# A decoder layer on eight cores: constants loaded two at a time, first positions found early, a GpSimd product cut by tokens

### What is the reference?

```python
x = x + self_attention(layernorm(x))       # 16 heads, relative positions
x = x + cross_attention(layernorm(x), ctx, mask)
# experts, x_norm from x
q = (x_norm @ wq).reshape(B, T, HEADS, 2, DIM_KEY)
sim = einsum('bthpd,hkpd->pbthk', q, keys)           # 64 keys a side
s1, i1 = top_k(sim[0], 16);  s2, i2 = top_k(sim[1], 16)
all_scores = s1[..., :, None] + s2[..., None, :]
final_scores, pk = top_k(all_scores, 16)
hidden = gelu(einsum(x_norm, expert_down[final_idx])) * relu(final_scores)
out = einsum(hidden, expert_up[final_idx])
```

### Which lines change?

Three edits. The constants are no longer issued together at head 2 but two at a time from head 5 to head 11, behind that head's loads. In the expert stage the positions of the first ten of sixteen groups (and the taking out of what was found) of tile t+1 are done right after its best keys, ahead of `one_hots(t)`; the remaining six stay where they were, and `total(t - 2)` moves to the head of tile t. In the last tile the ten groups are done too, on what is left there from that tile, and nothing reads them. GpSimd's product is cut into 8 pieces of 16 tokens by all 32 columns, each waiting for one copy, in place of 4 pieces of 8 columns by all tokens that wait for all copies; Gelu of the next tile and `result` wait for all of them.

```diff
-                if h == 2:
-                    prefetch(sp)
                 if h >= 3:
                     sp.wait_ge(even_ready, (h - 2) * QTILES)
                     load_qk(sp, h - 1)
+                if h >= 5:
+                    prefetch(sp, slice(2 * (h - 5), 2 * (h - 4)))
...
-def positions_of_best(nc, top, topi, sim):
-    for g in range(GS):
+def positions_of_best(nc, top, topi, sim, groups=range(GS)):
+    for g in groups:
...
+        EARLY = 10
...
-                    if t < QTILES - 1 and c % (NC // NG) == 0:
-                        pe.wait_ge(gw_ready, t * NG + c // (NC // NG) + 1)
+                    if t < QTILES - 1 and c == 0:
+                        pe.wait_ge(gw_ready, (t + 1) * NW)
...
-                if t > 0 and g % (NH // NG) == 0:
-                    act.wait_ge(gw_ready, (t - 1) * NG + g // (NH // NG) + 1)
+                if t > 0 and g == 0:
+                    act.wait_ge(gw_ready, t * NW)
...
-                    then(positions_of_best(nc, top, topi, sim), carry=True)
+                    then(positions_of_best(nc, top, topi, sim, range(EARLY, GS)), carry=True)
...
             for t in range(QTILES):
+                if t >= 2:
+                    total(t - 2)
                 positions(t)
...
                 if t + 1 < QTILES:
                     first_keys(t + 1)
-                if t >= 2:
-                    total(t - 2)
+                positions_of_best(nc, top, topi, sim, range(EARLY))
                 one_hots(t)
...
-                pool.wait_ge(w_copied, t * NW + NW)
-                for n in range(NG):
-                    cols = slice(n * (NC // NG), (n + 1) * (NC // NG))
-                    nc.gpsimd.tensor_tensor(wd[:, cols, :], gel[:, cols, :], wd[:, cols, :], ALU.mult).then_inc(gw_ready, 1)
+                for g in range(NW):
+                    pool.wait_ge(w_copied, t * NW + g + 1)
+                    toks = slice(g * P // NW, (g + 1) * P // NW)
+                    nc.gpsimd.tensor_tensor(wd[:, :, toks], gel[:, :, toks], wd[:, :, toks], ALU.mult).then_inc(gw_ready, 1)
...
-        def load_cross(sp):
+        def load_cross(sp, some):
...
-            for dst, src in loads:
+            for dst, src in loads[some]:
                 sp.dma_start(dst, src).then_inc(consts, 16)
```

More of the change, by code:

```diff
@@ L1358, in experts @@
         y_done = sem("f_y_done")
-        NH, NW, NG = NC // 4, P // 16, 4
+        NH, NW = NC // 4, P // 16
+        EARLY = 10
         WPARTS = 3
```

### Where does the old version spend its time?

The page is one execution under the profiler, slowest core; times in us unless marked ns, Lnnn a source line. Parts: engine busy times, 40 slices in busy tenths (PEclk is TensorE's granted clock), DMA queues, the critical chain, the costliest instruction groups (busy, mean ns, idle before and its releaser), DMA issues. The chain is left out here.

```text
span 673.1 us, 11596 instructions; the slowest of 8 cores (659.2 to 673.1 us)
## 1 busy us (share of the span) xinstructions
PE 552.0 (82%) x4310; PEld 466.2 (69%) x4310; DVE 518.7 (77%) x1631; ACT 299.3 (44%) x533; POOL 144.9 (22%) x144
## 2 busy tenths in 40 slices
PE   1790796999999999999977899588769974992958
PEld 0350685888888888888755887366767974892857
DVE  3641584777888898888757756899998998999890
ACT  1130573777678878887833543222510530240000
POOL 2323331223333333433024100000400050050000
PEclk9985686888899999999996978599988995996979
DMA  7251341111011111100029700000000000000000
GB/s 179 85 203 58 82 145 50 34 34 36 33 36 40 41 37 39 40 29 25 0 80 326 285 1 1 0 2 1 3 0 1 3 1 9 1 4 6 4 10 9
DMA packets 17864, 33.22 MB, mean 49 GB/s; under 512 B 3472, under 2 KB 11408, under 8 KB 17424
## 3 DMA queue, kind: packets, MB, share of 16 engines
q1 hardware_dynamic: 17808, 32.48, 14.9%
HBM read 27.24 MB, written 5.24 MB: 48 GB/s over the span
## 5 line engine op out<-in xcount | busy, mean ns | idle before, releaser
L412 PE MATMUL b_ps_s<-g_trig_r,b_uv 128*128 128x512 f32 x384 | 120.5, 425 | 11.7 <-DMA g_ks<-k_s 11.7
L533 DVE CUSTOM_DVE_ANT_0 b_sx<-b_ps_s,b_odd 128x512 f32<-128x512 f32 x128 | 83.2, 687 | 47.9 <-ACT b_odd L476 30.2
L493 ACT CAST b_pT<-b_ps_t 128x512 fp32r<-128x512 f32 x128 | 69.6, 589 | 48.5 <-PE b_ps_t L423 48.4
L412 PEld LDWEIGHTS b_ps_s<-g_trig_r,b_uv 128*128 128x128 f32 x384 | 73.6, 205 | 23.9 <-DMA g_ks<-k_s 12.3
L566 DVE TENSOR_TENSOR b_pT<-b_ps_t,b_pT 128x512 fp32r<-128x512 f32 x128 | 82.0, 682 | 7.4 <-ACT b_pT L493 7.4
L484 ACT ACTIVATE b_probs<-b_sx,b_nmax 128x1024 f32<-128x1024 f32 x64 | 73.9, 1155 | 9.2 <-DVE b_nmax L537 8.6
L435 PE MATMUL b_ps_o<-b_pT,g_vr 128*128 128x512 f32 x256 | 72.9, 411 | 1.7 <-DVE b_pT L566 1.6
L423 PE MATMUL b_ps_t<-g_ident,b_probs 128*128 128x128 f32 x512 | 71.4, 286 | 2.3 <-ACT b_probs L484 2.3
L423 PEld LDWEIGHTS b_ps_t<-g_ident,b_probs 128*128 128x128 f32 x512 | 63.4, 147 | 13.0 <-ACT b_probs L484 5.0
L1616 POOL TENSOR_TENSOR f_wd<-g_room,f_wd 128x1024 f32<-128x1024 f32 x12 | 29.0, 2448 | 200.6 <-ACT f_wd L1487 200.6
L1397 PE MATMUL f_ps_h<-g_xrT,g_dn 128*128 128x128 f32 x512 | 60.9, 281 | 4.5 <-ACT g_room L1479 4.5
(11 more groups left out here) (219 smaller groups left out, 870.5 us busy)
## 6 DMA issues: line engine op xcount, KB each, us to landing
g_ks<-k_s SPq DMA_DIRECT2D x16, 256.0 KB
g_dn<-in_f_dnT_dram SPq DMA_DIRECT2D x1, 4096.0 KB, 23.4
g_up<-in_f_up_dram SPq DMA_DIRECT2D x1, 4096.0 KB, 34.7
k_s<-a_parts SPq DMA_DIRECT2D x8, 256.0 KB
g_qv<-qv_s SPq DMA_DIRECT2D x32, 64.0 KB
g_qu<-qu_s SPq DMA_DIRECT2D x32, 64.0 KB
d_pT<-in_f_wqT_dram SPq DMA_DIRECT2D x1, 2048.0 KB, 11.3
a_x<-in_x_dram SPq DMA_DIRECT2D x4, 256.0 KB, 5.5
```

The lines of the kernel that those rows point to most:

```text
L412: nc.tensor.matmul(ps_s[:, s % 2, w, :], uv[:, u, pu, w, q], trig_r[:, pt, w, :], start=(n == 0), stop=False)
L493: nc.scalar.copy(pT[:, h % 2, 0, 4 * g:4 * g + 4, i * P:(i + 1) * P], ps_t[:, g, :].rearrange("p (j n) -> p j n", j=4)).then_inc(hi_done, 1)
L533: nc.vector.tensor_tensor_reduce(out=sx[:, s % 2, n * PAIRS:(n + 1) * PAIRS], in0=ps_s[:, s % 2, 0, :], in1=odd[:, s % 2, :], scale=1.0, s ...
```

### How long did it take before?

| what | value |
|---|---|
| median of 3 runs | 666.78 us (665.24 to 669.95) |
| profiled execution: its time, its span | 674.89 us, 673.1 us |
| span of the cores, shortest to longest | 659.2 to 673.1 us |
| busy in the span: TensorE, VectorE, ScalarE, GpSimd | 82%, 77%, 44%, 22% |
| GpSimd's product, L1616, one piece of 128x1024 | 2448 ns, 12 pieces |
| a GpSimd product of 128x512 in self-attention, L598 | 1287 ns |
| GpSimd's product of tile 0, tile 1, tile 2 | 479.73 to 489.35, 538.35 to 548.05, 594.82 to 604.47 us |

### What was expected?

The prediction took TensorE to set the pace in self-attention and VectorE in tiles 1 to 3 of the expert stage. Gains of 5.6 + 11.7 - 6 + 4.4 = 15.7 us gave 651.5 us, between 645 and 660.

### What happened to the run time?

The kernel now needs 3.3% less time.

The changed kernel takes 646.24 us (median of 4 runs, 644.02 to 647.77) against 668.37 us (4 runs) of the kernel before: ratio 0.9672, 95% interval 0.9599 to 0.9745, so 22 us or 3.3% faster. The profiled execution took 646.85 us, with a span of 645.1 us on its slowest core, and the eight cores lie between 639.3 and 645.1 us.

A forecast was written before the change was run, and what follows sets the result against it.

The forecast's parts named there:

- the operations under the product: Expert stage, VectorE's three groups under GpSimd's product: of 13.2 us above their undisturbed times 1.5 stays, 11.7 us gained.
- The wait for head 2's keys: Self-attention: TensorE stands 5.11 us for keys whose load was issued behind the fourteen constants; with constants later, the wait goes.
- the 5.1 us with 0.5 us for slower matmuls: Self-attention: 5.1 us for the wait, about 0.5 for three matmuls at 1.65 instead of 0.96 us; 5.6 us gained.
- VectorE held by the product: Expert stage, tiles 1 to 3: three VectorE operations fall under GpSimd's product, each waiting for a piece of 2.4 us.
- The product ends before these operations come: Expert stage: the product by tokens follows the copies and ends before VectorE's three operations, so most of 13.2 us goes.
- 6 us lost on the row masks: Expert stage: GpSimd's pieces fall under the last two row masks of three tiles, one piece per mask, 6 x 1.0 us.
- The early positions: Expert stage: ten early groups fill the 9.4 us of waits for transposed picks, except tile 3's 4.3; 4.4 us gained.
- 5.1 us of waits less 0.7: Expert stage: waits for transposed picks filled by early groups, 5.1 us, less 0.7 for the totals now ahead.
- The way to the other side: GpSimd's strided pieces much slower, holding row masks and pair sums, some 10 us a tile, ending near 675; slower 0.03.

### Why was the prediction right, and where its sum fell short?

The main cause of the gain of 22 us is that VectorE, which sets the pace of the expert stage, waits far less for GpSimd's product, with the load of head 2's keys as the second. With the product alone put back to four pieces behind all copies the kernel took 661.8 us, 15.5 us more than the changed kernel's 646.24; with the constants alone put back at head 2 it took 654.74 us, 8.5 us more; without the early positions the last pick came 1.4 to 3.9 us later, counted from the end of self-attention. The three add up to more than 22, as the early positions gain little or nothing with the old product.

- **The time, the direction and the range.** 651.5 us was forecast, between 645 and 660, and 646.24 measured. The sum was 15.7 us and the gain 22: right in kind, short by some 2 to 4 us in each of two terms, self-attention and the row masks, and long by 2 in a third, the operations under the product. The measured time lies 1.2 us inside the lower end of the range.
- **The wait for head 2's keys: right.** It was there (5.11 us on the slowest core before, 6.69 on another) and is gone; the reason forecast, that the key load stood behind the constants in the queue, was borne out by putting them back: the queue was held for 17 us and a wait of 6.0 to 7.6 us returned on every core.
- **Its size: too small.** The step that failed is the 5.1 us with 0.5 us for slower matmuls. Self-attention gave 7.3 to 9.4 us on the six cores that had run it without a lower clock. The slowest core's 5.11 was taken for all, while those six waited 6.3 to 7.2; and behind the stop TensorE ran slower not for three matmuls alone: on one core the granted clock was 0.50 (its level of 1.2 GHz) for 4 us and 0.85 in the mean of the next 4, an estimated 2.6 us of matmul time. The Trainium skill's page "TensorE: Matmul & The Clock Gate" ("What's actually happening") gives 1.2 GHz as the clock of an idle array; the trace agrees with its 0.50 behind the stop.
- **VectorE held by the product: right in mechanism.** The pair sums fell from 8.1 to 1.7 and from 4.6 to 2.4 us, as forecast but for a small thing: the 0.29 us taken as the first sum's undisturbed time is the first tile's alone, and in the later tiles it takes 0.5. The Trainium skill, "SBUF — State Buffer", section "Who interferes with whom", says that a VectorE instruction with two SBUF inputs contends with a GpSimd instruction that reads SBUF, and that the loser waits for the whole of the other. The trace agrees: a sum of 0.5 us takes 2.6 under pieces of 2.4 us and 1.5 under pieces of half that length; with the product cut to 2 of 128 tokens it takes 0.5.
- **"The product ends before these operations come": missed for the cast** (the positions made bf16, just ahead of the sums). It kept 5.7 of 7.0 us, where 3.0 is free, because the product still runs when it starts (455.95 to 469.37 against 468.57). The early positions brought it forward: without them it took 3.0. So 9.9 us went in place of 11.7.
- **6 us lost on the row masks: nearly three times too much.** They rose from 35.6 to 37.8 us, 2.2 us. It was assumed that each of the last two masks of three tiles waits for a piece; two of these six did, by 1.1 us each, for a piece also waits for a mask. One piece took up to 3372 ns where 1298 is the median, and the product of a tile took 11.5 to 13.6 us in place of 9.7. That made ScalarE's Gelu wait 11.8 us for the product in place of 7.6, which did not show in VectorE's pace: with the product cut to 2 of 128 tokens, what VectorE gained is its own cast and masks (4.9 of 5.1 us).
- **The early positions: right as to the waits, without their price.** 5.1 us of waits less 0.7 was forecast. The waits fell from 9.4 to 4.6 us: the first three tiles' were filled and the last tile's 4.64 stayed idle, as forecast. No groups are done in the last tile, though the description of the change has them there. Taking the early positions out cost only 1.4 to 3.9 us, as the cast then came free. That their worth hangs on the product was not seen: with the product put back to four pieces of columns, the stretch from the first tile's pick to the last tile's took 165.2 to 171.1 us over the cores, as against 170.8 to 171.8 in the kernel before, since cast and sums then fall deeper under the product.
- **The way to the other side** (strided pieces much slower, 10 us a tile) did not come about: the median piece of 16 tokens took 1298 ns, against 1287 ns for a product of the same 128x512 in self-attention before.

Summed anew from the rows: self-attention 7.3 to 9.4; expert stage 9.9 - 2.2 + 4.8 - 0.8 (the totals, now ahead of the picks) = 11.7, where 12.8 was measured on one core. The rows are those of the slowest core of each execution; where the 1.1 us left come from is open.

### What carries over to other kernels?

Look at an operation's shortest and longest time beside its mean: a sum that takes 0.28 us once and 2.6 in three other tiles points to an engine that runs beside it, and cutting that engine's work into pieces that follow their inputs can move it out of the way (15.5 us here). When two engines hold one another, let the waits fall on the one that is off the critical path, and judge work moved into an idle slot by what it then brings forward into the other's way. Loads that are not urgent can cost the pace-setting engine when they stand in a queue ahead of one that is; count the slack of the next urgent load first.

### What did the runs show of the hardware that was not expected?

- **Issuing a load can take long when many are issued back to back.** Fourteen loads back to back held the sync engine's queue for some 17 us (16.5 at head 5), single ones up to 4.89 us; spread by two with each head, each of them took 0.42 to 0.51 us on core 4.
- **The same burst has another price at another head:** a wait of 6.5 us and 8.5 us of time at head 2, at most 2.6 us of wait and 1.5 us of time at head 5. The burst began 27.6 us before the keys were needed at head 2 (74.62, with TensorE free at 102.2) and 30.2 us before at head 5 (116.69 and 146.9).
- **The cast waited out the product, a pair sum only one piece.** In the changed kernel the cast ended 0.6 us behind the product's last piece in tiles 1 and 2; in tile 2 it took 2.40 us where 0.74 is free, 1.66 us more, and a piece is 1.3. Under eight pieces of columns the first pair sum took 1.5 us where 0.5 is free.
- **A lower granted clock on a pair of cores, under full load.** In the profiled execution of the kernel before, cores 2 and 3 stood at 0.81 for some 100 us of self-attention while others had 1.00 at the same busy time. Core 2:

```profile
130.00:140.00 10.00, 10.00 (x52) 8.65 (x51) 8.76 (x21) 6.73 (x12) 2.93 (x4) 0.81 0.13 37
```

Core 4 of the same execution:

```profile
130.00:140.00 10.00, 10.00 (x58) 8.50 (x57) 8.23 (x19) 8.51 (x16) 3.98 (x4) 1.00 0.11 41
```

Self-attention took 272.4 and 273.1 us on these two cores, 261.6 to 262.9 on the others, and that execution 674.89 us. A burst of loads is not its condition: cores 2 and 3 had means of 0.890 and 0.883 in the kernel without early positions too, which issues the constants by two. No run here shows what brings it about.
